# Experts: turned rows and turned activations of a step in one PSUM bank, with one rounding

### What is the reference?

```python
x = x + 0.5 * ffn(layernorm(x))      # change acts here
x = x + attn(layernorm(x))
x = x + 0.5 * ffn(layernorm(x))      # and here

# ffn: 8 experts, two for each row
probs = softmax(x @ gate_weight.T); top_w, top_i = top_k(probs, 2)   # normalised, rerouted
gu = einsum('nh,efh->enf', x, gate_up_proj)      # 256 -> 512, for each expert
g, u = split(gu, 2)
y = einsum('enf,ehf->enh', silu(g) * u, down_proj)   # 256 -> 256
out = einsum('ne,enh->nh', combine, y)
```

### What does the change do?

The turned rows of tile t+4 and the turned activations of tile t-3 now go into the two halves of one PSUM bank in the same step, and ScalarE and VectorE each split both with one instruction. The banks that this frees give the gate-and-up product and the down product three banks each in place of two. The rings in SBUF have six places in place of four, the activations are turned three steps behind (two before), the rows four ahead (three), the down product comes six steps behind (four) and the scatter fourteen (twelve).

```diff
--- before.py
+++ after.py
@@ -590,34 +590,45 @@
 
     with ExitStack() as ctx:
         M = Mem(nc, ctx, tag)
-        RING = 4
-        X_AHEAD, H_BEHIND, Y_BEHIND = 3, 2, 4
-        STORE_BEHIND = 12
+        RING = 6
+        X_AHEAD, H_BEHIND, Y_BEHIND = 4, 3, 6
+        STORE_BEHIND = 14
+        BANKS = 3
+        LAST = MT + H_BEHIND
         xg = M.sb("xg", [P, RING, D])
-        xT = [M.sb(f"xT{part}", [P, RING, DC, P], F32R) for part in range(2)]
-        hT = [M.sb(f"hT{part}", [P, RING, DC, P], F32R) for part in range(2)]
-        sg = M.sb("sg", [P, 2, F])
+        turned = [M.sb(f"turned{part}", [P, RING, 2, DC, P], F32R) for part in range(2)]
+        sg = M.sb("sg", [P, BANKS, F])
         hid = M.sb("hid", [P, RING, F])
         y = M.sb("y", [P, RING, D])
-        psX, psH, psG, psY = ([M.ps(f"{n}{i}", [P, 512]) for i in range(2)] for n in ("psX", "psH", "psG", "psY"))
+        psT = [M.ps(f"psT{i}", [P, 2, DC, P]) for i in range(2)]
+        psG, psY = ([M.ps(f"{n}{i}", [P, 512]) for i in range(BANKS)] for n in ("psG", "psY"))
         x_loaded, y_stored = ([M.sem(f"{n}{i}") for i in range(RING)] for n in ("x_loaded", "y_stored"))
-        xt_done, xhigh_ready, xlow_ready, gu_done, sg_ready, hid_ready, ht_done, hhigh_ready, hlow_ready, y_done, \
-            y_ready = (
-                M.sem(n) for n in ("xt_done", "xhigh_ready", "xlow_ready", "gu_done", "sg_ready", "hid_ready",
-                                   "ht_done", "hhigh_ready", "hlow_ready", "y_done", "y_ready"))
+        turn_done, high_ready, low_ready, gu_done, sg_ready, hid_ready, y_done, y_ready = (
+            M.sem(n) for n in ("turn_done", "high_ready", "low_ready", "gu_done", "sg_ready", "hid_ready", "y_done", "y_ready"))
         block = ctx.enter_context(nc.Block())
 
         def some(t):
 
             return 0 <= t < MT
 
-        def chunks(ps):
-            return ps[:, 0:D].rearrange("p (c t) -> p c t", c=DC)
+        def turn_of_x(t):
+
+            return t
+
+        def turn_of_h(t):
+
+            return t + H_BEHIND + X_AHEAD
+
+        def filled(t):
+
+            halves = [h for h, n in ((0, t + X_AHEAD), (1, t - H_BEHIND)) if some(n)]
+            return slice(halves[0], halves[-1] + 1)
 
         @block.gpsimd
         def _(pool):
             def gather(t):
-                wait(pool, xt_done, t + 1 - RING)
+                if t >= RING:
+                    pool.wait_ge(turn_done, turn_of_x(t - RING) + 1)
                 nc.gpsimd.indirect_dma_start(xg[:, t % RING, :], None, xn_dram,
                                              bass.IndirectOffsetOnAxis(ap=R.token[:, t:t + 1], axis=0)).then_inc(x_loaded[t % RING], 16)
 
@@ -637,41 +648,41 @@
 
         @block.tensor
         def _(pe):
-            def transpose_x(t):
-                s = t
-                pe.wait_ge(x_loaded[t % RING], 16 * (t // RING) + 16)
-                wait(pe, xlow_ready, t - 1)
-                for c in range(DC):
-                    ins = nc.tensor.transpose(psX[s % 2][:, c * P:(c + 1) * P], xg[:, s % RING, c * P:(c + 1) * P], T.ident[:])
-                ins.then_inc(xt_done, 1)
-
-            def transpose_h(t):
-                s = t
-                pe.wait_ge(hid_ready, t + 1)
-                wait(pe, hlow_ready, t - 1)
-                for c in range(DC):
-                    ins = nc.tensor.transpose(psH[s % 2][:, c * P:(c + 1) * P], hid[:, s % RING, c * P:(c + 1) * P], T.ident[:])
-                ins.then_inc(ht_done, 1)
-
-            def product(out, lhsT, s, e, cols):
+            def turn(t):
+
+                u = t + X_AHEAD
+                out = psT[u % 2]
+                wait(pe, low_ready, u - 1)
+                if some(t - H_BEHIND):
+                    h = t - H_BEHIND
+                    pe.wait_ge(hid_ready, h + 1)
+                    for c in range(DC):
+                        ins = nc.tensor.transpose(out[:, 1, c, :], hid[:, h % RING, c * P:(c + 1) * P], T.ident[:])
+                if some(t + X_AHEAD):
+                    x = t + X_AHEAD
+                    pe.wait_ge(x_loaded[x % RING], 16 * (x // RING) + 16)
+                    for c in range(DC):
+                        ins = nc.tensor.transpose(out[:, 0, c, :], xg[:, x % RING, c * P:(c + 1) * P], T.ident[:])
+                ins.then_inc(turn_done, 1)
+
+            def product(out, u, half, e, cols):
 
                 passes = [(a, b, c) for c in range(DC) for a, b in ((0, 0), (0, 1), (1, 0))]
                 for n, (a, b, c) in enumerate(passes):
-                    ins = nc.tensor.matmul(out, lhsT[a][:, s % RING, c, :], W.parts[b][:, c, bass.ds(e, 1), cols].rearrange("p a f -> p (a f)"),
+                    ins = nc.tensor.matmul(out, turned[a][:, u % RING, half, c, :],
+                                           W.parts[b][:, c, bass.ds(e, 1), cols].rearrange("p a f -> p (a f)"),
                                            start=(n == 0), stop=(n == len(passes) - 1))
                 return ins
 
             def gate_up(t, e):
-                s = t
-                pe.wait_ge(xlow_ready, t + 1)
-                wait(pe, hid_ready, t - 1)
-                product(psG[s % 2][:], xT, s, e, slice(0, 2 * F)).then_inc(gu_done, 1)
+                pe.wait_ge(low_ready, turn_of_x(t) + 1)
+                wait(pe, hid_ready, t + 1 - BANKS)
+                product(psG[t % BANKS][:], turn_of_x(t), 0, e, slice(0, 2 * F)).then_inc(gu_done, 1)
 
             def down(t, e):
-                s = t
-                pe.wait_ge(hlow_ready, t + 1)
-                wait(pe, y_ready, t - 1)
-                product(psY[s % 2][:, 0:D], hT, s, e, slice(2 * F, EW)).then_inc(y_done, 1)
+                pe.wait_ge(low_ready, turn_of_h(t) + 1)
+                wait(pe, y_ready, t + 1 - BANKS)
+                product(psY[t % BANKS][:, 0:D], turn_of_h(t), 1, e, slice(2 * F, EW)).then_inc(y_done, 1)
 
             def word(n):
 
@@ -687,83 +698,59 @@
                     gate_up(t, expert(t))
                 if t % UT == UT // 2 and some(t + UT // 2):
                     words[t // UT + 1] = word(t // UT + 1)
-                if some(t - H_BEHIND):
-                    transpose_h(t - H_BEHIND)
-                if some(t + X_AHEAD):
-                    transpose_x(t + X_AHEAD)
+                if t < LAST:
+                    turn(t)
                 if some(t - Y_BEHIND):
                     down(t - Y_BEHIND, expert(t - Y_BEHIND))
 
-            for t in range(X_AHEAD):
-                transpose_x(t)
-            for t in range(MT + Y_BEHIND):
+            for t in range(-X_AHEAD, MT + Y_BEHIND):
                 body(t)
 
         @block.scalar
         def _(act):
-            def high_x(t):
-                s = t
-                act.wait_ge(xt_done, t + 1)
-                wait(act, gu_done, t + 1 - RING)
-                nc.scalar.copy(xT[0][:, s % RING], chunks(psX[s % 2])).then_inc(xhigh_ready, 1)
-
-            def high_h(t):
-                s = t
-                act.wait_ge(ht_done, t + 1)
-                wait(act, y_done, t + 1 - RING)
-                nc.scalar.copy(hT[0][:, s % RING], chunks(psH[s % 2])).then_inc(hhigh_ready, 1)
+            def high(t):
+                u, part = t + X_AHEAD, filled(t)
+                act.wait_ge(turn_done, u + 1)
+                wait(act, gu_done, min(u - RING + 1, MT))
+                wait(act, y_done, u - RING - H_BEHIND - X_AHEAD + 1)
+                nc.scalar.copy(turned[0][:, u % RING, part], psT[u % 2][:, part]).then_inc(high_ready, 1)
 
             def copy_y(t):
-                s = t
                 act.wait_ge(y_done, t + 1)
-                wait(act, y_stored[s % RING], 16 * (t // RING))
-                nc.scalar.copy(y[:, s % RING, :], psY[s % 2][:, 0:D]).then_inc(y_ready, 1)
+                wait(act, y_stored[t % RING], 16 * (t // RING))
+                nc.scalar.copy(y[:, t % RING, :], psY[t % BANKS][:, 0:D]).then_inc(y_ready, 1)
 
             def gated(t):
-                s = t
                 act.wait_ge(gu_done, t + 1)
-                wait(act, hid_ready, t - 1)
-                nc.scalar.activation(sg[:, s % 2, :], psG[s % 2][:, 0:F], ACT.Silu).then_inc(sg_ready, 1)
-
-            for t in range(X_AHEAD):
-                high_x(t)
-            for t in range(MT + Y_BEHIND):
+                wait(act, hid_ready, t + 1 - BANKS)
+                nc.scalar.activation(sg[:, t % BANKS, :], psG[t % BANKS][:, 0:F], ACT.Silu).then_inc(sg_ready, 1)
+
+            for t in range(-X_AHEAD, MT + Y_BEHIND):
                 if some(t):
                     gated(t)
-                if some(t - H_BEHIND):
-                    high_h(t - H_BEHIND)
-                if some(t + X_AHEAD):
-                    high_x(t + X_AHEAD)
+                if t < LAST:
+                    high(t)
                 if some(t - Y_BEHIND):
                     copy_y(t - Y_BEHIND)
 
         @block.vector
         def _(dve):
-            def low_x(t):
-                s = t
```

(29 more changed lines are left out.)

### What did one profiled run look like?

How to read it: one execution, slowest core, us unless ns; L and a number is a source line. 1 busy time by engine, 2 the same in 40 slices (tenths; PEclk the granted TensorE clock), 3 DMA queues, 4 the chain that set the end, 5 groups by cost and what they waited for, 6 DMA issues and landing times. The chain is left out here.

```text
span 1274.9 us, 22859 instructions
## 1 busy us (share of the span) xinstructions
PE 1066.3 (84%) x7042; PEld 644.0 (51%) x7044; DVE 841.9 (66%) x2542; ACT 668.5 (52%) x1676; POOL 427.3 (34%) x439
## 2 busy tenths in 40 slices
PE   3539999984884899999999999999869469999950
PEld 2328888872441244444444444444347248888840
DVE  7774444436983988888888888888137764444427
ACT  5504555542663167676777667777636315555520
POOL 6416777751445200000000000000038237777730
PEclk9999999996996599999999999999889659999985
DMA  9502333326648524444444444440057213333339
GB/s 309 173 13 90 104 103 104 105 83 214 211 136 181 68 34 64 65 65 64 68 61 61 60 60 60 61 60 11 11 178 238 65 38 96 104 105 100 104 116 333
DMA packets 109440, 133.05 MB, mean 104 GB/s; under 512 B 30032, under 2 KB 83728, under 8 KB 109328
## 3 DMA queue, kind: packets, MB, share of 16 engines
q1 hardware_dynamic: 91280, 89.65, 31.3%
q0 software_dynamic: 13824, 37.77, 9.3%
q10 hardware_dynamic: 4224, 4.19, 0.9%
HBM read 82.68 MB, written 48.50 MB: 103 GB/s over the span
## 5 line engine op out<-in xcount | busy, mean ns | idle before, releaser
L1394 ACT ACTIVATE t_prob<-t_psS 128x512 f32<-128x512 f32 (+3 forms) x768 | 326.3, 494 | 172.2 <-PE t_psS L1326 148.4
L1414 DVE CUSTOM_DVE_ANT_0 t_psR<-t_psR,all_causal 128x128 f32<-128x128 f32 (+3 forms) x512 | 245.2, 503 | 46.1 <-PE t_psR L1304 42.5
L1304 PE MATMUL t_psR<-stacks_kst,stacks_qst 96*128 96x512 bf16 (+3 forms) x768 | 230.8, 345 | 22.3 <-PEq L874 15.9
L1323 PE MATMUL t_psS<-stacks_qst,stacks_kst 99*128 99x512 bf16 (+3 forms) x768 | 223.7, 332 | 2.3 <-ACT t_prob L1394 1.5
L1418 DVE TENSOR_REDUCE t_maxp<-t_psR 128x1 f32<-128x512 f32 x256 | 175.4, 685 | 22.8 <-PE t_psR L1304 22.3
L1304 PEld LDWEIGHTS t_psR<-stacks_kst,stacks_qst 96*128 96x128 bf16 x768 | 70.1, 98 | 194.2 <-DVE t_maxp L1414 95.7
L1337 PE MATMUL t_psO<-t_prob,t_vst 128*32 128x512 f32 (+3 forms) x1536 | 163.6, 498 | 3.0 <-ACT t_prob L1394 1.1
L1294 POOL COPY t_vst<-stacks_values 128x512 f32<-128x512 f32 x16 | 9.8, 616 | 423.4 <-DMA stacks_kst<-qk_parts 423.0
L660 PE MATMUL ae_psG<-a_w,ae_xT 128*128 x432 | 113.9, 399 | 0.0
L660 PE MATMUL be_psG<-b_w,be_xT 128*128 x432 | 112.9, 397 | 0.0
L1326 PE MATMUL t_psS<-all_causal_t,all_ident_bf 128*128 128x128 bf16 x512 | 109.6, 221 | 0.0
(11 more groups left out here) (284 smaller groups left out, 1779.4 us busy)
## 6 DMA issues: line engine op xcount, KB each, us to landing
qk_parts<-q_parts SPq DMA_DIRECT2D x32, 384.0 KB, 2.6
stacks_qst<-qk_parts SPq DMA_DIRECT2D x96, 128.0 KB, 4.9
stacks_kst<-qk_parts SPq DMA_DIRECT2D x96, 128.0 KB, 8.0
q_yk<-y_rows SPq DMA_DIRECT2D x16, 512.0 KB, 6.5
s_yk<-y_rows SPq DMA_DIRECT2D x16, 512.0 KB, 9.3
o_rows<-t_orow SPq DMA_DIRECT2D x32, 136.0 KB, 9.2
bl_raw<-o_rows SPq DMA_DIRECT2D x8, 544.0 KB, 4.0
a_w<-in_gate_up SPq DMA_DIRECT2D x8, 512.0 KB, 6.7
```

Of the source, the lines that this page charges most:

```text
L1304: nc.tensor.matmul(psR[bank][:, 0:w], qst[slot][0:KROWS, h, i * P:(i + 1) * P], kst[slot][0:KROWS, h, k0:k0 + w], start=True, stop=True).t ...
L1323: ins = nc.tensor.matmul(ps, kst[k][0:MROWS, h, j * P:(j + 1) * P], qst[k][0:MROWS, h, a:(c + 1) * 512], start=True, stop=a > j * P)
L1394: nc.scalar.activation(prob[j % 2][:, h, a:(c + 1) * 512], psS[n % ST_BANKS][:, a - c * 512:512], ACT.Exp, scale=DK ** -0.5).then_inc(exp_ ...
L1414: ins = nc.vector.tensor_tensor_reduce(psR[bank][:, 0:w], psR[bank][:, 0:w], T.causal[:, 512 - w:512], 1.0, -BIG, ALU.add, ALU.max, maxp[: ...
```

### How fast was the old version?

| what | value |
|---|---|
| time, median of 3 runs (lowest, highest) | 1277.44 us (1277.01, 1277.76) |
| time of the profiled execution | 1276.64 us |
| span of the profiled execution | 1274.9 us |
| TensorE matmuls busy, share of the span | 1066.3 us, 84% |
| VectorE, ScalarE, GpSimd busy | 841.9, 668.5, 427.3 us |
| gate-and-up matmuls, first and second expert phase (432 each) | 113.9 and 112.9 us busy |
| granted TensorE clock, mean | 0.929 |

### Did it help?

Slower: a run takes 0.83% more time than it did.

| what | before | changed |
|---|---|---|
| time, median (lowest, highest) of 8 runs each | 1277.28 us (1275.67, 1279.11) | 1288.15 us (1285.56, 1290.21) |
| ratio to before | | 1.0083, interval 1.0072 to 1.0094 |
| span of the profiled execution | 1274.9 us | 1286.9 us |

The changed kernel is slower by 0.83%, about 10.9 us; every one of its runs is slower than every run of before. The two profiled spans differ by 12.0 us.

The account below looks back on a forecast made before the run. TensorE was taken to bound the expert phases, with nothing from the middle; +0.95 us at the start and +0.65 us at the end made 1.6 us a phase, so 1277.4 + 3.2 = 1280.6 us, range 1276.5 to 1283.0.

Parts of the forecast that it names:

- nothing comes from the middle: Steady steps of both expert phases: TensorE stays busy, so time saved on ScalarE and VectorE turns idle; no gain expected.
- The rival way to a gain: Seams between products: fewer waits save 0.04 us a step, 5.8 us over 144 steps, about 1274.8 us; faster side 0.14.
- the start: Start of each expert phase: four gathers instead of three precede the first gate-and-up product, +0.95 us a phase.
- this product would meet the low clock again: First gate-and-up product of an expert phase: expected to run at the low clock again, 2.57 us.
- the end: End of each expert phase: seven stores instead of five, begun 1.9 us earlier, taking 2.55 us longer; +0.65 us.
- the work done ahead: Start of each expert phase: rows already turned by the later first product take off some 0.3 us.
- 1.6 us a phase, 3.2 us in all: Both expert phases: start +0.95 and end +0.65 us summed as the whole effect, giving 1280.6 us.

Follow-up runs that it names:

- the first four experiments: Ratios to before: merged layout with old depths 1.0029; before with new depths 1.0052; before with copies delaying both phases 1.0066; changed with rows three ahead 1.0074.

### Why was the prediction right in direction and wrong in size?

**Right: nothing comes from the middle.** The claim was that TensorE bounds the expert phases and that work saved on ScalarE and VectorE becomes idle time. The step stayed at 2.55 us (2.53 before) with TensorE busy throughout and the clock at 1.00, and with the merged layout but the old pipeline depths the steady stretch is the same. The rival way to a gain, that fewer waits would save 0.04 us a step, did not show.

**Right: the start.** Claimed was +0.95 us a phase: one gather more (1.26 us), less the turned rows already done. The first product came 1.34 us later in both phases, and in the first phase the work from first to last product was 0.6 us shorter, part of it because the clock had risen 0.5 us sooner; that leaves about 1.0 us. In the second phase the clock rose 4.2 us after the first product and not 2.0 us, and the work was 0.7 us longer. The claim that this product would meet the low clock again held, but it had been taken for a product wholly at the low clock: before, the clock rose within it (2.57 us), and changed, it ran at the low clock to its end (2.91 us) and so did part of the next.

**Too small: the end.** Claimed was +0.65 us a phase for two more stores behind the last step; measured is +1.40 us from the last product to the next phase's load. The seven stores began only 4.3 us before TensorE's end (277.52 and 281.78 us) where five had begun 2.8 us before it (277.93 and 280.72 us), 1.5 us earlier and not 1.9: in the changed kernel the last down products follow each other at 0.72 us in place of 0.8, and that quicker end of TensorE did nothing for GpSimd. That makes 1.1 us. The other 0.3 us lie between the last store and the next load: 5.44 us in the profiles with rings of six places, 5.12 us with four. Starts and ends together cost 5.5 us, where the prediction had 3.8 us before it took off the work done ahead.

**Wrong: that this was the whole sum.** The step that failed is "1.6 us a phase, 3.2 us in all": it took the later start of the next stage as a mere shift, and looked at TensorE's clock only inside the expert phase. In the two profiles, 12.0 us apart, 5.5 us are the longer starts and ends of the expert phases, and 5.0 us were lost at TensorE's low clock in code that the change does not touch: 4.0 us in the projections and 1.0 us at the start of attention. This second part is the main cause of the miss; the ends, 2.3 us above the forecast, are the smaller one. The rest is smaller still: 1.4 us at two waits for loads within attention, 1.0 us more, both phases together, from the load behind the phase to its first use, and about 0.9 us that came back between the projections and attention. Because the projections of attention began 1.6 us later after the rise of the clock in the first phase (202.7 us, not 201.1), their first work fell so that the clock rose 15.7 us after it and not 7.1 us; the low stretch was 34.1 us and not 23.9, and the projections took 92.7 us and not 88.7. Attention took 2.1 us more, 1.0 us of it at its start, where the low stretch grew by 3.4 us. What shows the cause is that time alone does it. The kernel before with only 1.6 us of copies on GpSimd, a mere wait, after its first expert phase took 1283.73 us, ratio 1.0039 (1.0025 to 1.0054), where the wait alone is 1.0013, and had the late rise. The changed kernel with 2.2 us of further waiting took 1286.10 us, ratio 1.0061 (1.0045 to 1.0078), where 1288.15 + 2.2 us would be 1.0100, and had the early rise, with the projections back at 88.7 us. A wait of 2.2 us after each phase of the kernel before cost 8.8 us in the median, 4.5 us more than the waiting; its one profile is its quickest run and has the early rise, so where the slower runs lost those 4.5 us is not shown.

The Trainium skill, "TensorE: Matmul & The Clock Gate", Part 1: The HAM clock gate, says that the low clock is the default state which activity releases, and that the monitor runs freely and does not start anew with a kernel, so that the moment of the change depends on where the first matmul lands. The traces agree in that equal work (5.75 us busy in the first 7.1 to 7.6 us of the projections) brought the rise at 7.1 us in one kernel and at 15.7 us in another. They differ in the size: the section puts the variation of that moment at 500 ns to either side, and here it was 8.6 us. The same section puts the cost of warming up below 1% of a typical span and calls it variable from run to run; here a late rise cost 4.0 us against an early one, 0.3% of the span, and it did not even out between runs: the kernel before lost 6.2 us in the median by 1.6 us of waiting.

**Why it was not evened out.** This is argued from the profiles and not shown by itself. If the moment were pure chance, the kernel before would have the late rise as often as the changed one, but 22 of the 23 runs of it that were taken beside the first four experiments lie between 1274.3 and 1280.1 us (one at 1282.4), and all runs of the changed kernel at 1285.6 us or above. The expert phase may tie the two together: it starts at the low clock, and after the rise its length is given by TensorE's steady work, so the next stage meets the clock's monitor at a similar point in most runs. What remains is the time between first product and rise, 2.4 to 4.6 us in the eight profiles, and kernels whose start lies near a border would have both outcomes: the kernel before with only the deeper pipeline ran from 1280.22 to 1289.02 us, and with 2.2 us of waiting after each phase from 1280.73 to 1287.61 us.

**What stays open.** The merged layout with the old depths cost 3.9 us in the median. About 1.4 us of it are seen in both its ends and the later first use of the load (0.5, 0.5 and 0.4 us), and its profile had the late rise; but its quickest runs (1279.3 to 1280.0 us) are still 2.5 to 3.2 us above the median of before, and no profile was taken of one of them. A candidate are the waits for loads in attention: all four profiles with the merged layout have one of 0.4 to 1.2 us at 63 to 64 us after attention's first exponential, and three of them one of 0.8 to 1.3 us at 279 to 280 us after it, while none of the four with separate banks has a wait at either place (two of these have waits of 0.4 to 0.8 us elsewhere). Why these loads land later was not found, so a part of the 10.9 us may belong to the layout after all. Nor is it known why the first use of the load behind each phase comes 0.35 and 0.66 us later in the changed kernel.

### What carries over to other kernels?

A deeper software pipeline saves only where a wait is shown; its price is paid at both ends of each phase, here 2.7 us a phase where TensorE had no idle time to fill. And a stage after a long pause of TensorE has a cost that hangs on when it starts: 2 us more or less ahead of it were worth 4 us within it. A change that moves such a start should be judged with a mere delay of the same size beside it, and the granted clock in the stages that it does not touch should be read before their time is put down to the change.

### What did the runs show of the hardware?

- The moment at which the clock rose was not a matter of the work done up to then: with the same instructions at the same spacing it came 7.1 us or 15.7 us after the first transposes of the projections, and a delay could make it later (kernel before, 1.6 us of delay: 15.0 us) or earlier (changed kernel, 2.2 us: 7.1 us).
- The record of the clock can lack its beginning. The page of before shows 9 in all slices of the first 100 us, that of the changed kernel 5 in slices 2 and 3, yet the first product of the first phase (at 96.31 us before, at 97.98 us changed) took 2.91 us in both, against 1.55 us at the clock of 1.00. Its matmuls follow each other at 0.43 us in both kernels, and at 0.23 us after the rise. Stages there should be compared by the lengths of matmuls, and the mean clock of a run (0.929 and 0.898) not at all.
- TensorE's clock can also fall in the middle of attention, and not in every kernel: in the changed kernel with 2.2 us of further delay it was at 0.50 from 722.1 to 725.5 us, after a wait of 1.31 us for a load, and attention lost about 1.6 us there beside the wait.
- Scatters on GpSimd left at most one in 1.28 us, so that products waiting for them leave in a queue, however quickly TensorE ends: seven took 8.6 us from the first start to the last end.
